# A graph network's node stages: chunks at a distance of two stages, and message sums opened ahead

**Trace summary.** How to read it: one execution, slowest core, us unless ns; L and a number is a source line. 1 busy time by engine, 2 the same in 40 slices (tenths; PEclk the granted TensorE clock), 3 DMA queues, 4 the chain that set the end, 5 groups by cost and what they waited for, 6 DMA issues and landing times. The chain is left out here.

```text
span 3105.2 us, 72962 instructions
## 1 busy us (share of the span) xinstructions
PE 2588.6 (83%) x27587; PEld 2364.7 (76%) x27587; DVE 2261.0 (73%) x6872; ACT 1726.1 (56%) x2826; POOL 2228.2 (72%) x2227
## 2 busy tenths in 40 slices
PE   7999569999389999579998589995889994699971
PEld 7998549999259999359998279995589994599971
DVE  8998655764236999659999559998468875578875
ACT  5554247876148888268886378883524443244442
POOL 7777737777637777677777677776477776777774
PEclk9999759999589999789999789997799996699985
DMA  8888628987229999359998289995178873588861
GB/s 277 313 325 279 205 81 300 375 328 258 65 74 319 342 343 336 118 190 332 343 341 279 72 283 338 342 342 188 23 255 278 270 256 97 155 260 272 264 192 41
DMA packets 331284, 757.13 MB, mean 244 GB/s; under 512 B 114547, under 2 KB 163389, under 8 KB 284252
## 3 DMA queue, kind: packets, MB, share of 16 engines
q1 hardware_dynamic: 252408, 669.39, 60.5%
q0 software_dynamic: 70912, 71.66, 11.1%
q10 hardware_dynamic: 7780, 14.10, 1.2%
HBM read 559.21 MB, written 195.71 MB: 243 GB/s over the span
## 5 line engine op out<-in xcount | busy, mean ns | idle before, releaser
L1592 PE MATMUL ps<-big 128*128 128x192 bf16 (+1 forms) x22854 | 2066.1, 248 | 0.6 <-issue 0.6
L694 POOL DMA_INDIRECT ringG<-tab,src_i x1638 | 1623.0, 991 | 538.1 <-issue 488.1
L1592 PEld LDWEIGHTS ps<-big 128*128 128x128 bf16 x22854 | 1926.4, 98 | 58.8 <-issue 15.6
L1068 DVE SCALAR_TENSOR_TENSOR ringG<-ringG,same 128x64 f32<-128x64 f32 x2075 | 585.7, 282 | 149.8 <-DMA ringG<-tab,src_i 83.9
L809 ACT ACTIVATE big<-big,ones 128x1408 bf16<-128x1408 bf16 x312 | 445.2, 1458 | 3.4
L1068 DVE SCALAR_TENSOR_TENSOR edge_side<-edge_side,same 128x64 f32<-128x64 f32 x1245 | 348.7, 280 | 10.0
L694 POOL DMA_INDIRECT ringG<-in_x,src_i x273 | 288.9, 1058 | 84.7 <-issue 82.3
L1178 DVE SCALAR_TENSOR_TENSOR ringG<-ringG,expo 128x65 f32<-128x65 f32 x830 | 239.2, 288 | 99.7 <-ACT ringG L828 21.9
L1037 DVE TENSOR_SCALAR big<-big,node_f 128x1408 bf16<-128x1408 int16 x405 | 238.5, 616 | 60.8 <-PE ps L1592 56.1
L804 ACT ACTIVATE big<-big,node_minus 128x1408 bf16<-128x1408 int16 x157 | 223.7, 1456 | 100.4 <-PE ps L1592 74.7
L779 ACT COPY big<-ps 128x384 f32<-128x384 f32 (+1 forms) x468 | 187.2, 455 | 159.6 <-PE ps L1592 157.5
(11 more groups left out here) (276 smaller groups left out, 2225.6 us busy)
## 6 DMA issues: line engine op xcount, KB each, us to landing
big<-kept SPq DMA_DIRECT2D x234, 1056.0 KB
big<-kept SPq DMA_DIRECT2D x78, 1408.0 KB
sums<-ringG SPq DMA_DIRECT2D x260, 256.0 KB
kept<-big SPq DMA_DIRECT2D x39, 1056.0 KB
edge_side<-q_at_start SPq DMA_DIRECT2D x156, 256.0 KB
sums_w<-ringG SPq DMA_DIRECT2D x104, 264.0 KB
ringG<-tab,src_i POOLq DMA_INDIRECT x1638
edge_side<-ef_mix SPq DMA_DIRECT2D x117, 160.0 KB
```

The lines of the kernel that those rows point to most:

```text
L694: return pool.indirect_dma_start(out=out_ap, out_offset=None, in_=table, in_offset=bass.IndirectOffsetOnAxis(ap=index, axis=0))
L1068: return v.scalar_tensor_tensor(now, before if u == 0 else source[:, (u - 1) * D:u * D], same[:, c:c + 1], now, ALU.mult, ALU.add)
L1592: mm = pe.matmul(ps[:, b, 0:256 + n] if wide else ps[:, b, to:to + n], hot[t][:, u * P:(u + 1) * P], opener[:, 0:256 + n] if wide else spl ...
```

**Starting point.**

| What | Value |
| --- | --- |
| Median of 3 runs | 3109.69 us |
| Profiled execution, time | 3107.25 us |
| Profiled execution, span | 3105.2 us |
| PE busy | 2588.6 us (83%) |
| VectorE (DVE) busy | 2261.0 us (73%) |
| POOL busy | 2228.2 us (72%) |
| ScalarE (ACT) busy | 1726.1 us (56%) |

**Task.**

```python
x = layernorm(x + gin(x, edges))                  # sum over neighbours, two-layer MLP, batch norm
x = layernorm(x + gin_mlp(x, edges))              # sum over neighbours, three-layer MLP (64-256-256-64)
h = x @ enc_W + enc_b                             # third network
for l in range(3):
    cat = concatenate([h[src], h[dst], edge_features])
    m = relu(cat @ msg_W1[l] + msg_b1[l]) @ msg_W2[l] + msg_b2[l]
    agg = segment_sum(m, dst)
    r, z = sigmoid(gates of agg and h)
    n = tanh(agg @ Wih_n + bih_n + r * (h @ Whh_n + bhh_n))
    h = (1 - z) * n + z * h
x = layernorm(x + relu(h @ ro_W1 + ro_b1) @ ro_W2 + ro_b2)
x = layernorm(x + gat(gat_relu(x, edges), edges)) # two attention layers with a softmax over the edges of a node
```

**Change tried.**

`wave` takes a distance from a table: in phases `gin1`, `gru0` and `gru1` stage k of chunk c stands at place k + 2c, in `gru2` at k + 2.5c, elsewhere at k + c as before. The counts on which the waits rest are taken from the same order. Besides, the matmul that opens a chunk's bank with the message sums carried from earlier rows, which stood behind the wait for that chunk's gathers, is issued for all seven chunks ahead of the phase.

```diff
+LAG = {"gin1": 2, "gru0": 2, "gru1": 2, "gru2": 2.5}
+
+
 def wave(phase):
 
     names = [name for name, _ in PHASES[phase]]
-    return [(names[k], step - k) for step in range(NC + len(names) - 1) for k in reversed(range(len(names)))
-            if 0 <= step - k < NC]
+    places = [(k + c * LAG.get(phase, 1), -k, names[k], c) for k in range(len(names)) for c in range(NC)]
+    return [(name, c) for _, _, name, c in sorted(places)]
...
+            def open_sums(l):
+
+                for c in range(NC):
+                    n = cols(c)
+                    pe.matmul(ps[0:W, c, 0:n.stop - n.start], last_row_wide(2 + l), spans[:, n], start=True, stop=False)
+
             def gathered_turned(l):
 
 
                 def go(c):
-                    n = cols(c)
                     pe.wait_ge(sums_in[c], 16 * len(tiles(c)) * (3 + l))
-                    pe.matmul(ps[0:W, c, 0:n.stop - n.start], last_row_wide(2 + l), spans[:, n], start=True, stop=False)
                     for j, t in enumerate(tiles(c)):
                         mm = pe.matmul(ps[0:W, c, j * P:(j + 1) * P], gN[:, t, 0:W], ident[:], start=False,
                                        stop=(t == tiles(c).stop - 1))
...
                 message_pass(l)
                 pe.wait_ge(summed, (3 + l) * NG)
+                open_sums(l)
                 pe.wait_ge(deg_ready, l + 1)
```

**Predicted.** No single engine's total bounds the kernel; a pass opens only when POOL has scattered the last chunk's rows and tables are out. Gains 5 + 5 + 16 + 6 = 32 us give 3078 us, range 3060 to 3100.

**Effect.** Run time stayed within half a per cent, down by 0.46%.

The changed kernel takes 3095.51 us (median of five, 3091.25 to 3096.65) against 3109.69 us: ratio 0.9954, interval 0.9940 to 0.9968. The forecast was 3078, so 14 us came where 32 were expected. The profiled execution's span is 3090.2 us (before 3105.2).

The account below looks back on a forecast made before the run.

Parts of the forecast that it names:

- 5 us each in gru0 and gru1: Between POOL's last sum gather and first scatter: the 4.95 us wait in gru0 ends, scatters start 5 us sooner, likewise gru1.
- 16 in gru2: POOL's 29.89 us idle in gru2: first scatter almost at once, table loads stay, last chunk's end decides; 16 us gained.
- 6 in gin1: Between the last chunk's entry and the encoder in gin1, PE nearly full: only the ramp's idle time filled, 6 us.
- counter-case: PE, ScalarE and VectorE wait on each other, about 1 us at some 15 places per phase: 3138 us; slower 0.04.

**Why the prediction was wrong: right chain, one term that wasn't there and one half eaten by table loads.**

The prediction had the direction and the mechanism, that POOL's idle time between node sums and scatters opens the next pass late, and it was too large: 3078 us forecast, 3095.5 measured, 14 us gained in place of 32. Its sum was 5 us each in gru0 and gru1, 16 in gru2, 6 in gin1. What is missing lies in two terms: by the profiles of the kernel before and the changed one, gin1 lost 2.6 us where 6 were to be gained, because PE, which opens the pass behind it, had no idle time to give; and gru2 gained 7.3 us of 16, because the new order raised ScalarE's table loads from 8 to 15. The range of 3060 to 3100 holds the measured time only because it was wide, gains of 10 to 50 us.

**The main cause of the gain.** With chunks two stages apart, the oldest chunk's last stage no longer stands behind the newest chunk's first one, so POOL scatters earlier, and in three phases POOL is the chain. In the passes behind gru0, gru1 and gru2 of the changed kernel POOL gathers rows with some 0.30 us between one and the next for 352 to 354 us and the next node stages begin 9.3 to 9.6 us after its last one; in the pass behind gru2, 351.7 us before the change and 351.9 after. So what POOL's first row gather of a pass gains, the kernel gains.

**gru0 and gru1 were right.** The forecast was 5 us each, from waits of 4.95 and 4.84 us that would end. Both became 0.30 us, and the two pieces, node stages with the pass behind them, took 4.2 and 4.3 us less (436.80 to 432.65, 437.32 to 433.03). The five profiles with the new order lie between 430.9 and 433.6 us for either piece, the two with the old one between 436.8 and 439.6. With the opening matmuls ahead but the old order, the waits stayed at 5.78 and 4.87 us and the kernel took 3108.8 us where the kernel before took 3105.7 on the same chip: the gain comes with the order. The order without those matmuls ahead was not run.

**gin1: the step that failed is that PE had idle time in the ramp.** The prediction counted 6 us of idle time that the new order would fill in the ramp, the start of gin1 while the chunks come in; none of its rows showed it. In the kernel before PE waits 9.6 us for the first sums, before it has a chunk to work on, and from its first matmul on it is busy 79.17 of the 81.88 us up to the encoder, PE's last product before the next pass: 2.7 us idle in all. In the ramp's first 13.86 us it is busy for 13.42 at a granted clock of 0.50, the lower level of 1.2 GHz, after 52 us in which it had worked for 2.0, so that even the little work at hand fills the time (in the changed kernel's ramp six matmuls of 512 columns take 5.32 us at a mean clock of 0.56, and the next six 2.99 us at 1.00). The changed kernel has 80.05 us busy of 84.20, and its encoder starts 91.4 us after the first sum gather in place of 89.1. The scatters did end 5.5 us sooner, counted from the first sum gather (104.25 to 98.74 us), but nothing waits for them: the pass is opened by PE's encoder and a load behind it, with PE's first matmul behind that load 17.4 and 17.5 us after the encoder's start in the two kernels. POOL then has its rows gathered early and waits 17.3 us at the end of the pass in place of 10.6. With gin1 alone put back the time didn't change (ratio 0.9959 against 0.9954), and the piece took 470 us; over all profiles it is 469.9 to 470.9 us in the old order and 472.9 to 474.8 in the new one.

**gru2: the mechanism was right, the size failed on ScalarE's table loads.** The prediction wrote that ScalarE's loads of 1.28 us "stay", and took 16 us, a figure that it didn't work out. The loads didn't stay, they grew: a greater distance brings stages together that were apart. A load comes when ScalarE turns from the sigmoids and tanh of the GRU cell to the square root of the norm (the root) or back. At a distance of one the root of the first chunk's norm, six stages behind the gates (the sigmoids), comes when the last chunk is at its gates, so that one chunk's sigmoids and the tanh of three are left to come between roots; at 2.5 a tanh and a pair of sigmoids stand behind each of the first four roots. Loads went from 8 to 15, 10.3 to 19.2 us, and POOL's scatters waited for ScalarE at five of the seven chunks, 22.9 us in place of the one wait of 29.9: 7.3 us were left of the 16, and 5.2 in a second profile with this order, that of the kernel with gin1's order alone put back.

With the square root left out, and all 15 loads with it, POOL's first row gather came at 80.0 us after its first sum gather in place of 89.7, the piece took 440.4 in place of 451.0 us, and the kernel 3083.9 us (0.9929 of the kernel before; with the loads 0.9954). At a distance of one the same omission moved nothing in this stretch (97.3 us without loads, 95.1 to 98.5 in three profiles with them); the kernel's time was 0.17% lower (ratio 0.9963 against 0.9980), with intervals that overlap. So by the stretch the order is worth 17 us there without any loads, and with them 3 to 9 us as the profiles are paired; the 10 to 12 us that leaving the roots out gives back at 2.5 (89.7 and 92.1 us with the loads, 80.0 without) are the loads', directly or by what they make the other engines wait. By the kernel's times the order is worth 0.34% without loads and 0.26% with them, which doesn't tell the two apart. That 17 us lies near the forecast 16 doesn't confirm that figure: the forecast kept its loads, and this kernel has none.

The Trainium skill's page "ScalarE: Activation LUTs", section "Table sets: the hidden batching unit", says to batch activations by table set, not by function, and lists tanh with exp's set and with sigmoid's. The trace agrees: as long as no root stands between them, sigmoid and tanh follow each other with no load; after a root the tanh loads one table and the sigmoid behind it loads another, 1.28 us each. The timeline of ScalarE before the change has both, first sigmoids, tanh and sigmoids without a load, then the same behind a root:

```profile
2205.42 0.68 ACT L858 ACTIVATE big<-ps,b_r 64x512 f32<-64x512 f32 x1
...
2208.86 0.72 ACT L858 ACTIVATE big<-big,b_n 64x512 f32<-64x512 f32 x1
2210.07 0.68 ACT L858 ACTIVATE big<-ps,b_z 64x512 f32<-64x512 f32 x1 [0.49 <-PE ps L1548]
...
2211.76 1.28 ACT L875 ACT_TABLE_LOAD   x1
2213.05 0.30 ACT L875 ACTIVATE rstd<-stat,eps 128x4 f32<-128x4 f32 x1
...
2213.94 1.28 ACT L858 ACT_TABLE_LOAD   x1
2215.24 0.72 ACT L858 ACTIVATE big<-big,b_n 64x512 f32<-64x512 f32 x1
2215.97 1.28 ACT L858 ACT_TABLE_LOAD   x1
2217.27 0.36 ACT L858 ACTIVATE big<-ps,b_z 64x128 f32<-64x128 f32 x1
```

**The counter-case** of the prediction, one more microsecond of mutual waiting at some 15 places in each phase, 60 us in all, did not come. The one set of node stages that the new order made longer is gin1, where the encoder starts 2.3 us later; 1.4 us of that is idle time of PE, and what it waits for there was not taken apart.

**Still open:** why the opening matmuls ahead are, alone, slightly harmful (ratio 1.0011, interval 1.0003 to 1.0020); how much the loads cost at a distance of one, between nothing by gru2's stretch and some 5 us by the kernel's time; and how gru2's 10 us at a distance of 2.5 divide between the loads themselves and PE's granted clock, which was 0.70 with them and 0.83 without in the 30 us behind the last sum gather.

**What to carry to other kernels.**

Spreading the stages of a software pipeline changes which stages stand side by side, so before sizing its gain list, for every in-order engine, what it must switch between neighbours in the new order; a switch that was rare may come once a chunk. An engine's idle time is worth something only if the next phase waits for that engine: look at what opens the next phase, phase by phase, since in this kernel it was PE in one and POOL in three. And a ramp isn't idle because its engine has little work; read its busy time at the clock that it has there.

**What the runs showed of the hardware.**

A table load takes 1.283 us here. In the changed kernel's gru2 a load that starts at 2219.30 has the instruction before it end at 2219.28 and the next activation start at 2220.60, within 0.02 us of it on either side: a switch costs 1.3 us. The Trainium skill's page "ScalarE: Activation LUTs", section "What ACT_TABLE_LOAD costs", gives 1.283 us for the load as well, but adds a drain of 1.38 us, 2.66 us for every switch; this trace doesn't show that part.
